# Second attention joined to the block of the stages ahead, with its first queries moved inside SBUF

**Profiler page.** The page is one execution under the profiler, slowest core; times in us unless marked ns, Lnnn a source line. Parts: engine busy times, 40 slices in busy tenths (PEclk is TensorE's granted clock), DMA queues, the critical chain, the costliest instruction groups (busy, mean ns, idle before and its releaser), DMA issues. The chain is left out here.

```text
span 1537.1 us, 24003 instructions
## 1 busy us (share of the span) xinstructions
PE 1433.8 (93%) x7405; PEld 1213.9 (79%) x7406; DVE 1101.4 (72%) x1735; ACT 840.1 (55%) x1956; POOL 351.9 (23%) x334
## 2 busy tenths in 40 slices
PE   4789999999999999999999998999996899799998
PEld 3668887878888888878888887888775899678877
DVE  7588888788788887887888247685563666677733
ACT  5377487475676676675674353464322777333221
POOL 4323333332333143153243110000001000043300
PEclk8899999999999999999999999999998899889999
DMA  5301210310311212112111003110006753054201
GB/s 175 136 28 47 90 59 22 110 40 20 116 34 53 83 55 68 55 48 89 34 48 55 22 28 128 42 42 14 1 1 114 155 98 56 4 165 126 66 14 41
DMA packets 68896, 99.20 MB, mean 65 GB/s; under 512 B 8391, under 2 KB 35688, under 8 KB 68712
## 3 DMA queue, kind: packets, MB, share of 16 engines
q1 hardware_dynamic: 61052, 83.21, 19.3%
q0 software_dynamic: 2240, 7.34, 1.7%
q10 hardware_dynamic: 5548, 7.94, 1.4%
HBM read 83.57 MB, written 14.89 MB: 64 GB/s over the span
## 5 line engine op out<-in xcount | busy, mean ns | idle before, releaser
L199 DVE SCALAR_TENSOR_TENSOR ncode<-nsign,ncode 128x512 f32<-128x512 bf16 (+1 forms) x462 | 363.8, 787 | 60.5 <-ACT nsign L731 28.2
L731 ACT ACTIVATE nsign<-nnorm 128x512 bf16<-128x512 f32 x420 | 247.6, 626 | 49.9 <-DVE ncode L199 45.3
L663 POOL CAST qk_hi<-raw_qk 128x512 fp32r<-128x512 f32 x62 | 45.5, 734 | 357.9 <-PE pj L936 355.1
L739 ACT ACTIVATE prob<-prob,nmax 128x128 f32<-128x128 f32 x256 | 99.2, 390 | 50.3 <-DVE nmax L851 50.3
L934 PE MATMUL pj<-v_hi,cT_hi 128*128 128x512 f32 x264 | 103.7, 393 | 3.3 <-ACT V L696 3.3
L934 PE MATMUL pj<-cT_hi,qk_hi 128*128 128x512 f32 x256 | 104.4, 408 | 0.3 <-ACT V L696 0.2
L935 PE MATMUL pj<-v_lo,cT_hi 128*128 128x512 f32 x264 | 102.8, 389 | 0.0
L934 PE MATMUL pj<-xT_hi,qk_hi 128*128 128x512 f32 x256 | 101.3, 396 | 1.3 <-ACT V L696 1.3
L936 PE MATMUL pj<-cT_hi,qk_lo 128*128 128x512 f32 x256 | 100.6, 393 | 0.0
L935 PE MATMUL pj<-cT_lo,qk_hi 128*128 128x512 f32 x256 | 100.5, 392 | 0.0
L935 PE MATMUL pj<-xT_lo,qk_hi 128*128 128x512 f32 x256 | 99.7, 389 | 0.0
(11 more groups left out here) (251 smaller groups left out, 3600.0 us busy)
## 6 DMA issues: line engine op xcount, KB each, us to landing
raw_qk<-in_wqk SPq DMA_DIRECT2D x31, 512.0 KB, 4.0
raw_o<-in_wo SPq DMA_DIRECT2D x32, 256.0 KB, 2.7
nraw<-in_nf_src POOLq DMA_DIRECT2D x28, 256.0 KB, 4.0
raw_v<-in_wv SPq DMA_DIRECT2D x28, 256.0 KB, 4.3
nf_dq<-nraw ACTq DMA_DIRECT2D x28, 256.0 KB, 2.7
qs<-q_rows SPq DMA_DIRECT2D x48, 128.0 KB, 5.5
raw<-nf_dq SPq DMA_DIRECT2D x22, 256.0 KB, 2.8
raw_first<-in_gq SPq DMA_DIRECT2D x18, 256.0 KB, 3.1
```

Of the source, the lines that this page charges most:

```text
L199: return dve.scalar_tensor_tensor(code, sign, float(NF4_CODE[k + 1]), code, op0=ALU.min, op1=ALU.max)
L663: pool.tensor_copy(dst, src).then_inc(s_whi, 1)
L731: act.activation(nsign[:, k % 4, :], nnorm[:, c % 2, :], ACT.Sign, bias=-nf4_threshold(lev)).then_inc(s_nsign, 1)
L739: e = act.activation(prob[:, h % 2, tile(b)], prob[:, h % 2, tile(b)], ACT.Exp, bias=nmax[:, h % 2, b:b + 1], accum_out=rsum[:, h % 2, b:b ...
```

**Timings so far.**

| what | value |
|---|---|
| median of three runs | 1537.84 us |
| profiled execution, its own time | 1538.91 us |
| its span | 1537.1 us |
| TensorE busy | 1433.8 us (93%) |
| VectorE busy | 1101.4 us (72%) |
| ScalarE busy | 840.1 us (55%) |
| GpSimd busy | 351.9 us (23%) |
| HBM traffic over the span | 64 GB/s |
| mean granted TensorE clock | 0.974 |

**Task.**

```
x = x + tanh(g_xattn[0]) * L0_xattn(layernorm(x), ctx, mask, ...)
x = x + tanh(g_ffn[0])   * L0_ffn(layernorm(x), w1, w2, w3)
x = x + tanh(g_xattn[1]) * L1_xattn(layernorm(x), ctx, ctx, Wq, Wk, Wv, Wo)
x = x + tanh(g_ffn[1])   * L1_ffn(layernorm(x), gate, up, down)

def L1_xattn(query, key, value, Wq, Wk, Wv, Wo):
    q = heads(query @ Wq, 32); k = repeat(heads(key @ Wk, 8), 4); v = repeat(heads(value @ Wv, 8), 4)
    probs = softmax(q @ k^T * 16 ** -0.5)
    return (probs @ v) @ Wo
```

**Change tried.**

- A single block now holds the first attention, the first feed-forward and the second attention. The clearing of semaphores and the barrier of all engines move to the end of the setup.
- The query weights are split during the down stage, in buffers that lie over memory that stage no longer uses.
- The query projection of the first token half waits only for the first four token tiles; the transposes of the last tile stand between projection groups 1 and 2.
- The queries of batches 0 and 1 go from `q_hi` and `q_lo` to `qs` directly, SBUF to SBUF, in 24 transfers per batch in place of 6 from DRAM. The store to DRAM comes after them and serves the later batches.

```diff
+            nc.clear_and_free_semaphores(sems)
+            nc.all_engine_barrier()
+            sems.clear()
             flow = stack.enter_context(ExitStack())
             M.block = flow.enter_context(nc.Block())
             phase(attention0_phase, pbias, wqk0, wv0, wo0, nf4_src)
...
         phase(ffn0_phase, wq1, nf4_src)
-        flow.close()
-        nc.clear_and_free_semaphores(sems)
-        nc.all_engine_barrier()
...
         phase(attention1_phase, wo1, gq, gs, gz, nibble_shift)
+        flow.close()
         phase(ffn1_phase, gq, gs, gz, out)
...
-        block = local.enter_context(nc.Block())
+        block = M.block
...
+            def load_first_queries(b):
+                for r in range(8):
+                    for part, src in enumerate((q_hi, q_hi, q_lo)):
+                        sp.dma_start(qs[rows16(r % 2, part), b, r // 2::4, :].bitcast(F32),
+                                     src[r * DH1:(r + 1) * DH1, :, tile(b)].bitcast(F32)).then_inc(s_in[b], 16)
...
             for b in range(2):
                 sp.wait_ge(s_zero, b + 1)
                 load_keys(b)
+            sp.wait_ge(s_qlo, KT)
+            for b in range(2):
+                load_first_queries(b)
             store_queries(0)
-            sp.wait_ge(s_qout[0], 16 * 2 * KT)
-            load_queries(0)
-            load_queries(1)
             for k in range(KT):
                 sp.wait_ge(s_w_lo, k + 1)
                 sp.wait_ge(s_proj, 2 * KT)
...
             for b in range(2, NB):
+                if b == 2:
+                    sp.wait_ge(s_qout[0], 16 * 2 * KT)
...
         def _(pool):
+            pool.wait_ge(M.down_done, NB)
...
         def _(act):
-            for k in range(KT):
-                act.wait_ge(M.s_wraw[k], 16)
-                act.activation(w_hi[:, k, :], M.w_raw[:, k, :], ACT.Copy).then_inc(s_w_hi, 1)
             for n in range(2 * KT):
                 j, t = divmod(n, KT)
+                if n == 2:
+                    before.high(act, NB - 1)
...
         def _(dve):
...
-            for k in range(KT):
-                split_w(k, k + 1)
             for n in range(2 * KT):
                 j, t = divmod(n, KT)
+                if n == 2:
+                    before.low(dve, NB - 1)
...
         def _(pe):
             for n in range(2 * KT):
                 j, t = divmod(n, KT)
+                if n == 2:
+                    before.transpose(pe, NB - 1)
+                if n % KT == 0:
+                    pe.wait_ge(before.s_lo, QUAD * (j + 1))
                 if n >= 4:
                     pe.wait_ge(s_qlo, n - 3)
+                else:
+                    pe.wait_ge(M.down_added, n + 5)
...
                     if j == 0:
-                        pe.wait_ge(s_in[b % 2], 192 * (b // 2 + 1))
+                        pe.wait_ge(s_in[b % 2], 480 + 192 * (b // 2))
...
@@ ffn0_phase, ScalarE, down stage @@
+                if b == 2:
+                    act.wait_ge(s_gu, 2 * len(PAIRS))
+                if 2 <= b < 2 + KT:
+                    act.wait_ge(M.s_wraw[b - 2], 16)
+                    act.activation(M.w1_hi[:, b - 2, :], M.w_raw[:, b - 2, :], ACT.Copy).then_inc(M.s_w_hi, 1)
...
@@ ffn0_phase, VectorE, down stage @@
+                if 2 <= b < 2 + KT:
+                    dve.wait_ge(M.s_w_hi, b - 1)
+                    dve.tensor_tensor(M.w1_lo[:, b - 2, :], M.w_raw[:, b - 2, :], M.w1_hi[:, b - 2, :],
+                                      ALU.subtract).then_inc(M.s_w_lo, 1)
...
@@ ffn0_phase, TensorE, down stage @@
-            for b in range(NB + 1):
-                if b == NB:
-                    ln.transpose(pe, b - 1)
-                    break
+            for b in range(NB):
```

More of the change, by code:

```diff
@@ L126, in flamingo @@
         M.w_raw = sb("w1_raw", [P, KT, D], F32)
-        M.s_wraw = [nc.alloc_semaphore(f"s_a1_wraw{k}") for k in range(KT)]
-        phase(ffn0_phase, wq1, nf4_src)
-        flow.close()
-        nc.clear_and_free_semaphores(sems)
-        nc.all_engine_barrier()
[L133 to L137, removed]
+        M.s_wraw = [sem(f"s_a1_wraw{k}") for k in range(KT)]
+        M.s_w_hi = sem("s_a1_w_hi")
+        M.s_w_lo = sem("s_a1_w_lo")
+        with ExitStack() as above_wT:
+            M.raw_first = sb("raw1_first", [P, 3, D], I32, above_wT)
+            M.scale_first = sb("scale_first", [P, 3, D], F16, above_wT)
+            M.zeros_first = sb("zeros_first", [P, 3, D], U8, above_wT)
+            M.shift = sb("shift", [P, 1], I32, above_wT)
+            sb("skip_shift", [P, 120], F32, above_wT)
+            M.w1_hi = sb("w1_hi", [P, KT, D], F32R, above_wT)
+            sb("up_to_codes", [P, 32512], F32, above_wT)
+            M.w1_lo = sb("w1_lo", [P, KT, D], F32R, above_wT)
+        phase(ffn0_phase, wq1, nf4_src)
+        sb("home_of_first", [P, 3 * D + 3 * D // 2 + 3 * D // 4 + 128], F32)
         M.s_first_in = [sem(f"s_f1_in0{u}") for u in range(3)]
@@ L1069, in attention1_phase @@
     LAG_T, LAG_V = 3, 4
-    s_w_hi = sem("s_a1_w_hi")
-    s_w_lo = sem("s_a1_w_lo")
+    s_w_hi, s_w_lo, before = M.s_w_hi, M.s_w_lo, M.before
     s_proj = sem("s_a1_proj")
@@ L1096, in attention1_phase @@
     with ExitStack() as local:
-        w_hi = sb("w1_hi", [P, KT, D], F32R, local)
-        w_lo = sb("w1_lo", [P, KT, D], F32R, local)
+        w_hi, w_lo = M.w1_hi, M.w1_lo
+        sb("home_of_w1", [P, 2, KT, D], F32R, local)
         q_hi = sb("q1_hi", [P, KT, TOK], F32R, local)
@@ L1571, in ffn0_phase @@
         ln = TailNorm(M, sem, "a1_ln", xn)
+        M.before, M.down_done, M.down_added = ln, s_down, s_acc
         block = M.block
@@ L1658, in _ @@
                     signs(N_LATE // len(LATE_PAIRS) - 2)
-            for b in range(NB + 4):
+            for b in range(NB + 2):
+                if b == 2:
[3 more added lines that the diff above has]
+                    act.activation(M.w1_hi[:, b - 2, :], M.w_raw[:, b - 2, :], ACT.Copy).then_inc(M.s_w_hi, 1)
                 if b < NB:
@@ L1764, in split @@
                                       ALU.subtract).then_inc(s_hs_lo, 1)
-            for b in range(NB + 3):
+            for b in range(NB + 2):
                 if b < NB:
                     split(b)
+                if 2 <= b < 2 + KT:
+                    dve.wait_ge(M.s_w_hi, b - 1)
+                    dve.tensor_tensor(M.w1_lo[:, b - 2, :], M.w_raw[:, b - 2, :], M.w1_hi[:, b - 2, :],
+                                      ALU.subtract).then_inc(M.s_w_lo, 1)
                 c = b - 2
@@ L1779, in _ @@
                     ln.normalize(dve, c)
-            dve.wait_ge(s_acc, NB)
         @block.tensor
```

**Forecast.** The prediction took the output weights, queued behind 48 small transfers and eight stores, to bound the second attention's start. It added +1 us for that wait and 1 us for the barrier: 1537.84 + 2, rounded down to 1539 us, range 1530 to 1547.

**Outcome.** The edit cost 0.77% of the run time.

| kernel | median | runs | ratio to the kernel before, 95% interval |
|---|---|---|---|
| before | 1537.13 us | 4 | |
| changed | 1550.43 us (1549.68 to 1555.78) | 4 | 1.0077 (1.0054 to 1.0100) |

The change makes the kernel slower by 13.3 us by the medians, by 8 to 15 us by the interval. The execution that was profiled after the change took 1555.78 us (span 1553.8), 5 us more than the other three, and its down stage ends 7.4 us later than in the profile before. The two profiles are therefore compared from the end of the down stage on, and not by their absolute times.

A forecast was written before the change was run, and what follows sets the result against it.

The forecast's parts named there:

- The projections end about 11 us earlier, and it does not reach the end: Second attention's query projections 0 and 1: 96 matmuls end at about 1174 instead of 1185, without shortening the kernel.
- One wait replaces another: ScalarE's third softmax step: output weights, behind small transfers and eight stores, land near 1196, about where before; +1 us.
- The start of the small transfers: SyncE's queue: small transfers follow the split of the first half of the queries, at about 1164.
- A smaller transfer may take about 0.42 us to issue, 48 take 20 us: SyncE's queue: 12 loads took 7.05 us; a smaller one about 0.42 us, so 48 end near 1184.
- the stores and the loads behind them: After 48 transfers end near 1184: eight stores, 2 MB at 244 GB/s, 8 us; first output weights land near 1196.
- the 1 us forecast: Net loss at the wait for the output weights, landing near 1196 where softmax stood until 1195.18: +1 us.
- the first scores were to start 11 us earlier: TensorE, second attention: first scores can start near 1177, not 1188.43.
- The setup's barrier costs 1 us: After the setup: added semaphore clear and barrier stand on the path, estimated at 1 us.
- The forecast of no change: Whole kernel: 1539 us, range 1530 to 1547, against 1537.84 before; chance 0.74 for the same.
- The strongest way to slower: SyncE's queue: 0.59 us per small transfer, 48 take 28 us, weights near 1203, kernel 1547 us; slower had chance 0.13.

**Why the prediction was wrong.**

- **Main cause of the outcome.** SyncE issues the 48 small transfers of the first queries one after the other, 0.66 us each, 31.65 us in all, and the output weights stand behind them (and behind eight stores) on the same queue. ScalarE's third softmax step waits 20.50 us for those weights, and TensorE with it. With the small transfers alone put into the kernel before, that kernel took 1562.59 us (ratio 1.0148). With the transfers alone taken out of the changed kernel, the time was 1529.39 us (0.9931). With half of them issued by GpSimd the changed kernel took 1537.21 us (0.9985).
- **"The projections end about 11 us earlier, and it does not reach the end": right for this change.** The projections run on at the full clock behind the down products and end 11.8 us earlier than before, counted from the transposes of the last token tile but one. The gain is real: without the small transfers the kernel is 8 to 13 us faster than before. The longer queue took the gain back, as was said, and 13 us more.
- **"One wait replaces another": right in kind.** The wait that ends last was the one named, for the output weights, behind the transfers and the eight stores. The start of the small transfers was right too: 13.4 us behind the same transposes, as forecast.
- **"A smaller transfer may take about 0.42 us to issue, 48 take 20 us": this is the step that failed.** The estimate put the issue of a smaller transfer below the 0.59 us of one of 128 KB (12 in 7.05 us). Measured: 0.66 us for one of 32 KB. The issue time did not fall with a quarter of the bytes, so four times as many transfers took 31.65 us instead of 7.05. The error is about 11.6 us; the stores and the loads behind them took 1.6 us less than assumed (10.4 us from the last issue to the first split of the weights, against 12). With the 1 us forecast the two give 11 us, and 10.85 were measured between those transposes and the first split. By the same step the first scores were to start 11 us earlier; they started 6.6 us earlier.
- **"The setup's barrier costs 1 us": not settled.** Put alone into the kernel before, the barrier cost 2.7 us by the medians, with an interval of 0.2 to 5 that holds the 1 us too.
- **Sum.** The forecast of no change, 1539 us in a range up to 1547, missed by the size of one term. Small transfers alone (23.4 us lost) and the rest alone (9.8 us gained) give 13.6 us, against 13.3 measured, 8 to 15 by the interval. The strongest way to slower, the issue at 0.59 us each with 1547 us, was the right mechanism at nearly the right price (its own steps, 1164 + 28 + 12, give 1204 for the weights and so 1548 us). It should have been the likelier case, since 0.59 was the price of the very query loads that were replaced.

The trace of the kernel before had prices that speak against scaling by size. In these rows of its SyncE queue a key load moves 64 KB and a store 256 KB:

```profile
1161.92 5.55 SPq L1134 DMA_DIRECT2D kd<-k_rows  x12
...
1169.62 0.32 SPq L1147 DMA_DIRECT2D q_rows<-q_hi  x1
```

So 64 KB took 0.46 us to issue, 128 KB 0.59 and 256 KB as little as 0.32: the time did not follow the bytes. None of these rows showed 0.66 either, and none of them is a transfer inside SBUF. Why this form took the longest stays open.

**What to carry to other kernels.**

Price a transfer by its issue as well as by its bytes. Take the issue time per transfer from the nearest rows, do not scale it down with the size, and leave room above it where no row has a transfer of the new form: cutting 12 transfers from DRAM into 48 of a quarter of the size inside SBUF multiplied the time on the queue by 4.5. Then look at what stands behind them on the same queue: here it was not the data of the transfers, but the weights issued after them, that stopped the pipeline. A detour through DRAM that is issued in few transfers and overlaps with other work can be the cheaper way: here it was cheaper by 21 us (1529.39 against 1550.43).

**What the runs showed of the hardware.**

- A transfer of 32 KB from SBUF to SBUF (16 partitions) took longer on the issuing engine (mostly 0.59 to 0.62 us, 0.66 from one to the next) than the later query loads from DRAM with four times the bytes (six in 2.89 us, 0.48 each). GpSimd issued the same small transfers at 0.50 us each. The Trainium skill, page "Perfetto Trace Analysis", section "DMA Optimizations", says that splitting may help where the DMA engines are generally idle. Here they were idle for three quarters of the time, and splitting was what cost the time.
- Where a barrier behind the setup was added to the kernel before, an idle stretch of 2.45 us instead of 1.87 came with a granted clock of 0.62 instead of 1.00 (the two levels are 1.2 and 2.4 GHz). TensorE started 0.36 us later behind the pause (57.19 against 56.83), and its first result was read out 2.2 us later. In another kernel with the same barrier and the same pause of 2.45 us, the clock in that stretch was 1.00 and the result came 0.95 us later, so the pause by itself does not explain the low clock.
- What the other 5 us of the changed kernel's profiled execution were lost to was not traced further; its three other executions are 5 us shorter.
